# A round's bank additions in two halves, one behind each of the next round's first two pairs of masks

**Profiler page.** One profiled execution on the slowest core, in us unless ns is written; L12 is line 12 of the kernel. 1 busy time (PEld: TensorE's weight loads), 2 busy tenths in 40 slices (PEclk: granted clock), 3 DMA queues, 4 the chain that ended last, 5 costly groups with the idle time before them and its releaser, 6 DMA issues. The chain is left out here.

```text
span 3512.8 us, 71851 instructions
## 1 busy us (share of the span) xinstructions
PE 3207.6 (91%) x30598; PEld 2245.4 (64%) x30598; DVE 2377.6 (68%) x3566; ACT 1530.3 (44%) x2240; POOL 457.8 (13%) x609
## 2 busy tenths in 40 slices
PE   8899999979877999987899997879999799899999
PEld 6699999944445444435756664559998667444444
DVE  7788988745468988508889891969999643233332
ACT  4767777635443233124534511257776432111111
POOL 1200000001135111105512321300000000000000
PEclk9999999989989999998999999889999999999999
DMA  7541211133243000024512321721110320111110
GB/s 279 163 157 42 55 43 48 25 135 125 98 168 129 18 19 25 18 75 142 168 48 83 116 87 53 313 71 45 32 43 25 121 78 37 75 63 63 63 63 33
DMA packets 206620, 302.54 MB, mean 86 GB/s; under 512 B 116048, under 2 KB 133328, under 8 KB 199008
## 3 DMA queue, kind: packets, MB, share of 16 engines
q1 hardware_dynamic: 179872, 211.13, 18.8%
q0 software_dynamic: 26448, 87.05, 6.4%
HBM read 200.42 MB, written 96.67 MB: 85 GB/s over the span
## 5 line engine op out<-in xcount | busy, mean ns | idle before, releaser
L1718 PE MATMUL o<-Xa,WT 128*128 128x512 f32 x1024 | 445.3, 593 | 0.0
L542 ACT ACTIVATE M<-arow,fac 128x2048 bf16<-128x2048 f32 x192 | 372.0, 1994 | 134.0 <-PE room L720 133.7
L1022 PE MATMUL room<-R,above 128*128 128x195 bf16 x2048 | 403.2, 248 | 15.7 <-DVE under L945 12.8
L720 PE MATMUL room<-R,M 128*128 128x66 bf16 x12288 | 389.6, 193 | 9.2 <-issue 5.9
L720 PEld LDWEIGHTS room<-R,M 128*128 128x128 bf16 x12288 | 386.6, 97 | 10.9 <-issue 6.9
L1744 PE MATMUL zps<-XW,edges 128*128 128x256 bf16 x3072 | 346.9, 276 | 38.2 <-issue 21.6
L1744 PEld LDWEIGHTS zps<-XW,edges 128*128 128x128 bf16 x3072 | 302.1, 99 | 85.8 <-issue 33.3
L1939 DVE SCALAR_TENSOR_TENSOR below<-E,th 128x2048 bf16<-128x2048 f32 x148 | 354.8, 2453 | 1.3
L1718 PEld LDWEIGHTS o<-Xa,WT 128*128 128x128 f32 x1024 | 193.0, 190 | 239.9 <-issue 239.9
L875 ACT ACTIVATE above<-arow,fac 128x1024 bf16<-128x1024 f32 x256 | 277.0, 1138 | 91.5 <-PE room L1022 90.3
L618 DVE TENSOR_TENSOR M<-M,adjT 128x2048 bf16<-128x2048 bf16 x192 | 227.1, 1216 | 58.7 <-ACT M L542 58.7
(11 more groups left out here) (418 smaller groups left out, 5320.3 us busy)
## 6 DMA issues: line engine op xcount, KB each, us to landing
edges<-tiles_dram SPq DMA_DIRECT2D x64, 512.0 KB, 3.9
arow<-arow_dram SPq DMA_DIRECT2D x24, 1024.0 KB, 5.1
raw<-in_adj SPq DMA_DIRECT2D x16, 1024.0 KB, 5.0
a<-in_adj SPq DMA_DIRECT2D x16, 1024.0 KB, 6.8
XW<-parts SPq DMA_DIRECT2D x16, 768.0 KB, 8.7
x<-in_x SPq DMA_DIRECT2D x32, 256.0 KB, 5.2
seq<-seq_dram SPq DMA_DIRECT2D x128, 64.0 KB, 4.1
tiles_dram<-adjT POOLq DMA_DIRECT2D x16, 512.0 KB, 7.6
```

The source lines that it names most:

```text
L542: nc.scalar.activation(M[(NT * h + j) % NM][:], arow[h % 2][:], ACT.Relu, bias=fac[:, 5, j, h:h + 1], scale=STEEP) \
L720: ins = nc.tensor.matmul(acc[k][:, t % PER].rearrange("p v w -> p (v w)"), M[(NT * h + j) % NM][:, cols(t, P)], R[:, slot, j, p].rearrange ...
L1022: ins = nc.tensor.matmul(acc[k][:, side].rearrange("p q w -> p (q w)"), mask, rows.rearrange("p q w -> p (q w)"), start=(j == 0 and n == 0 ...
L1718: ins = nc.tensor.matmul(o[:], WT[u % 2][:, j, :], Xa[:, j, :], start=(j == 0), stop=(j == NT - 1))
```

**Starting point.**

| what | value |
|---|---|
| time, median of 3 runs | 3508.63 us (3508.58 to 3511.84) |
| the profiled execution's own time, and its span | 3514.6 us, 3512.8 us |
| share of the span: PE, DVE, ACT | 91%, 68%, 44% |
| bank additions (L952): number, start of the first and the last, each | 128, 2362.8 and 2773.5 us, 554 ns |
| matmuls of the rounds (L1022): first and last start | 2325.7 and 2773.2 us |
| PEld and PE waiting for the additions, whole stage | 24.6 us in 85 waits, and 4.8 us in one |
| DVE waiting for ACT's raw masks, whole stage | 16.7 us in 17 waits |
| PE waiting for DVE's `under` masks, whole stage | 12.8 us in 19 waits |

**Computes.**

```python
Wh = jnp.einsum('nf,hfd->hnd', x, W)            # 8 heads of 64 features
e_src = jnp.einsum('hnd,hd->hn', Wh, a1)
e_dst = jnp.einsum('hnd,hd->hn', Wh, a2)
e = jax.nn.leaky_relu(e_src[:, :, None] + e_dst[:, None, :], 0.2)
e = jnp.where(adj[None] > 0, e, NEG)
att = jax.nn.softmax(e, axis=-1)
h = jnp.einsum('hnm,hmd->hnd', att, Wh)
```

**Patch.** Before, all 8 additions of round r-1 stood in `end(r-1)`, which VectorE comes to behind the masks of pairs 0 and 1 of round r. Now the additions of banks 0 to 3 stand behind the masks of pair 0, and those of banks 4 to 7 stay where they were, at the head of `end`. A wait on `order` is put ahead of the early four, for the multiplication in the `end` before that read `S`. Operations, shapes and numbers of instructions stay the same otherwise.

```diff
+            def add_up(r, banks):
+                for k in banks:
+                    dve.wait_ge(sums_done, TH * r + k + 1)
+                    nc.vector.tensor_reduce(S[:, k], acc[k][:].rearrange("p v q w -> p v w q"), AX.X, ALU.add).then_inc(sums_read, 1)
+
             def end(r):
                 h, u, t0 = r // HALVES, r % 2, r % HALVES * TH
                 link = Link(dve, order, 3 * r)
-                for k in range(TH):
-                    dve.wait_ge(sums_done, TH * r + k + 1)
-                    nc.vector.tensor_reduce(S[:, k], acc[k][:].rearrange("p v q w -> p v w q"), AX.X, ALU.add).then_inc(sums_read, 1)
+                add_up(r, range(TH // 2, TH))
                 dve.wait_ge(sums_read, TH * (r + 2))
...
                 for jp in range(PAIRS):
                     if r:
                         masks(r, jp)
+                    if jp == 0 and r:
+                        if r >= 2:
+                            dve.wait_ge(order, 3 * (r - 1))
+                        add_up(r - 1, range(TH // 2))
                     if jp == LEAD - 1 and r:
                         if r == 1:
                             dve.wait_ge(fac_done, 2)
                         end(r - 1)
                     for step, (g, t) in steps.get(jp, ()):
                         step(g, t)
+            add_up(ROUNDS - 1, range(TH // 2))
             end(ROUNDS - 1)
```

**Estimate beforehand.** The prediction took VectorE's chain to set early borders, with no work removed and late rounds already full. Ten borders at 0.63 us plus 0.3 gave a gain of 6.6 us, or 0.19%: 3502.0 us, range 3499.0 to 3506.0.

**Outcome.** The edit hardly moved the run time (-0.33%).

The changed kernel takes 3500.0 us (median of 8 runs, 3495.81 to 3503.73), the kernel before 3511.78 us in the 8 runs that it is compared with (3508.58 to 3516.7). The ratio is 0.9967, with a 95% interval of 0.9958 to 0.9976: faster by 0.33%, or 11.8 us, between 8.4 and 14.7.

A forecast was written before the change was run, and what follows sets the result against it.

The forecast's parts named there:

- The main cause: Borders of early rounds: four additions moved into VectorE's 1.29 us idle wait for pair 1's raw mask gain about 0.6 us.
- VectorE's chain: Early borders: TensorE waits a little for pair 2's masks, ready at 2594.66, so VectorE's advance sets when the round goes on.
- The other half of the idle time: Early borders: about 0.6 us of the 1.29 us idle time is gained; the other half becomes a wait for bank 3.
- strongest way to the other side: Eleven borders: waiting for bank 3 delays pair 1's masks 1.27 us and everything behind, 3522.6 us; slower by over 0.2%: 0.05.
- The size of a border: Borders into rounds 2 to 11: VectorE reaches 2588.7 instead of 2589.28, about 0.6 us each, summed as 10 x 0.63.
- the price of the two masks of pair 1: VectorE at an early border: masks of pair 1 start near 2584.3, behind bank 3's addition, and end near 2586.8.
- The first border: Border into round 1: VectorE is behind there, so moving its work brings nothing.
- The last rounds: Last rounds: VectorE is busy for 29.55 of 30 us, so moving its work brings nothing.
- The border into round 12: Border into round 12: the early additions gain perhaps 0.3 us.
- Within 0.2%: Whole kernel: time within 0.2% of before, chance 0.53; faster by over 0.2% had 0.42, slower by over 0.2% 0.05.

**Why the prediction was right in its mechanism and too small in its sum.**

**The main cause, as forecast.** A round multiplies eight pairs of tiles, each with masks that VectorE makes out of a raw mask from ScalarE; at the border of two rounds VectorE also adds up the old round's eight PSUM banks. In the kernel before, at the borders into rounds 2 to 11, VectorE stood idle for 0.85 to 1.47 us until the raw mask of the new round's pair 1 came, and only behind the masks of that pair did it add up the banks. The change puts four of the eight additions into that time. A round falls from 27.75 to 27.02 us, ten rounds by 7.4 of the measured 11.8 us, and a kernel with the early four at these ten borders alone was 8.4 us faster (ratio 0.9976, 0.9967 to 0.9986).

**VectorE's chain is the one that counts, as forecast.** With no, two, four and all eight additions early, TensorE started on pair 2 of round 9, which needs the masks behind the additions, 8.57, 7.63, 7.85 and 8.64 us after the old round's last weight load, and the round ended 19.18 to 19.19 us after that start each time. With all eight early the weight loads' waits for banks were all but gone (24.6 us before, 0.5), yet the time was that of the kernel before (ratio 1.0001, 0.9991 to 1.0011). Shorter waits of TensorE at the banks are not where the gain of these rounds comes from.

**The other half of the idle time became a wait, as forecast.** The fourth bank is final late: the four early additions took 2.57 us where four without waiting took 1.97, and the masks of pair 1 started 1.2 us after their raw mask was there. The prediction's strongest way to the other side was that this delay holds up everything behind it, for 3522.6 us. It did not, because TensorE needs those masks later: at the border into round 9 the masks of pair 1 were ready at 2580.62, and TensorE's first load for them came at 2584.78, without a wait. With only two early VectorE waits at the banks for 0.16 us (1.19 us for two additions that take 1.03 without a wait), the masks of pair 1 are not delayed, and a round takes 26.8 us.

**The size of a border was a little low.** The sum took 0.63 us for a border, and the times that the prediction worked out give 0.58 (2589.28 - 2588.7); measured were 0.74 (7.40 over ten borders). The step that failed is the price of the two masks of pair 1: taken as 2.5 us, they took 2.39 (2578.15 to the next addition at 2580.54), and in the kernel before 2.40 (2583.03 to 2585.43). These masks also started 2.01 us ahead of the old round's last load, where 1.91 were forecast. In part this is because the first of the masks, and the first addition behind them, each started 0.08 us ahead of the recorded end of the operation before.

**The first border was given nothing, and gave about 1 us.** The prediction said that VectorE is behind at the border into round 1, so that moving its work brings nothing. This step failed. VectorE is behind TensorE there, but it was idle too. VectorE of the kernel before at this border:

```profile
2360.42 1.23 DVE L942 TENSOR_TENSOR above<-above,adjT 128x2048 bf16<-128x2048 bf16 x1 [0.85 <-ACT above L875]
```

These 0.85 us are filled now. And here the wait that ends last is another: in the kernel before TensorE waited 4.8 us for the first bank, and for no masks behind it in that round, so additions that come sooner count at once. From the stage's start to the end of round 1 it took 78.69 and 78.42 us in two traces with the old order at this border, 77.79, 77.79 and 77.74 in three with four or two early, and 77.21 with all eight early, which in the later rounds gained nothing.

**The last rounds gave nothing, as forecast.** From round 13 on VectorE is busy for 29.5 of 30 us before and after, and a round takes 25.9 us in both. The border into round 12, for which 0.3 us were forecast, gave 0.1 (26.0 us before, 25.9 after).

**What the sum could not hold.** The attention stage gained 7.40 + 0.90 + 0.09 = 8.4 us by the two traces; forecast were 6.6. The measured 11.8 us has an interval of 8.4 to 14.7, and the traces put the other 3.7 us behind the attention, in code that the change does not touch (739.6 against 735.9 us). Of these, 2.3 lie in one place, between the first `zps` matmul behind the rounds and the first `tw` one: 34.6 us before, 32.3 now. In this stretch TensorE's granted clock (the third figure from the end) was 0.81 over 9 us in the kernel before (0.50, the lower level, from 3048 to 3051), and 1.00 at the same place in the changed one:

```profile
3044.00:3053.00 9.00, 6.46 (x12) 2.64 (x11) 7.27 (x4) 0.00 (x0) 0.00 (x0) 0.81 0.42 146
```

```profile
3037.00:3046.00 9.00, 8.23 (x20) 3.72 (x21) 6.58 (x5) 2.10 (x2) 0.00 (x0) 1.00 0.36 131
```

The other kernels split in the same way, and not by what they gained. With all eight early, which gained nothing, the clock was 1.00 there and the part behind the rounds took 736.7 us; with two early at every border it was 0.81 and 739.0 us; with the early four at the ten borders alone 0.79 and 739.4 us, at the first border alone 0.79 and 739.9 us. So these 3.7 us go for the larger part with the clock of the single execution, and not with the order of the additions. How often each kernel meets the lower clock there is not shown, as each left one trace.

**How near the forecast came, and why.** The forecast of 3502.0 us lay 2 us from the measured 3500.0, in part by luck: it stood on a time before of 3508.63, from three runs, where eight runs gave 3511.78, and this error of 3 us made up for more than half of the 5 us that were missing in the gain. "Within 0.2%" was called the likeliest case, and the measured ratio is beyond it, at 0.33%.

**What to carry to other kernels.**

Look for an idle gap in the in-order engine whose chain sets the next round, and move into it just as much of its later work as is ready by then: two additions fitted whole (26.8 us a round), four overran it by a wait for the fourth bank (27.0), eight lost all of it again (27.8). Ask at each border which wait ends last: in the repeating rounds removing TensorE's waits for banks, the more visible ones, bought nothing, while at the first border, where TensorE waited for the banks alone, sooner additions gave about 1 us. Gains of some microseconds in 3500 are read from the periods of the rounds, which repeat within 0.05 us, rather than from whole times, which spread over 12 us.

**What the runs showed of the hardware that was not expected.**

At the first border TensorE's clock takes part. Stretches of the kernel before, and then of the changed one; the third figure from the end is the granted clock, as a share of full speed:

```profile
2363.00:2369.00 6.00, 5.47 (x36) 4.81 (x37) 5.86 (x12) 1.55 (x2) 0.00 (x0) 0.52 0.00 0
```

```profile
2363.00:2369.00 6.00, 4.32 (x33) 3.68 (x34) 5.86 (x10) 1.84 (x2) 0.00 (x0) 0.72 0.01 3
```

Before, TensorE had stood idle for 4.9 us ahead of 2363.49, and the clock then stood at its lower level, 1.2 GHz, for nearly all of the six microseconds (0.52). After, it did part of the first pair at once and waited for 2.67 us, and the clock was at 0.72. The Trainium skill ("TensorE: Matmul & The Clock Gate", section "What's actually happening") gives just these two levels, 1.2 and 2.4 GHz, with the lower one behind idle time; the trace agrees, with 0.50 in the stretch 2363 to 2366 before. The gain at this border does not hang on the higher clock: with the early four at this border alone the clock was 0.59 in the six microseconds at the same distance from the stage's start (2358 to 2364), and round 1 still ended 0.95 us sooner than before.

The end of round 0, whose code is the same in all six kernels, came 43.80 to 46.71 us after the stage's start, while the end of round 1 came within 77.21 to 78.69: TensorE's early or late end in round 0 is evened out by its wait for VectorE's additions, 4.8 us for the first bank in the kernel before and 2.67 us for the fifth in the changed one.
